# The opening of an attention and FFN kernel, rewritten chunk by chunk

## The diff under test

PE works through k and v of the first half of x chunk by chunk: chunk c of `project(0)`, then chunk c of v units 0 and 1; then two chunks of `project(1)` with v units 2 and 3; then the rest, with project(2) and project(3) after chunks 2 and 3 of v. The first halves of v's weights are loaded ahead of k's rest; the tables of the first half come ahead of x5, those of the second ahead of load 3; y comes after loads 4 and 5. q's first half is split in the opening by ACT and DVE (`FIRST_SPLITS`) and no longer by POOL. Some subtractions and additions go from DVE to POOL (`qk_low` 0, 4, 5, `rotated(5)`). The sixth rope projection is made before step 0 and not in it. `turn_p`, `scores`, `project_v`, norms and splits of step 0 stand in another order on all engines. The banks of rope units 4 and 5 and of v units 2 and 3 are exchanged. No instruction of the later steps is changed.

```diff
-    FIRST_SPLITS = [(("wk", 0, 0), slice(0, 1)), (("wk", 0, 0), slice(1, C)),
-                    (("wv", 0, 0), slice(0, C // 2)), (("wv", 0, 0), slice(C // 2, C))]
+    FIRST_SPLITS = [(("wk", 0, 0), slice(0, 1)), (("wv", 0, 0), slice(0, C // 2)),
+                    (("wk", 0, 0), slice(1, C)), (("wv", 0, 0), slice(C // 2, C)), (("wq", 0, 0), slice(0, C))]
...
-            return (ps_m[:], ps_o[:], free_bank[0], free_bank[2], ps_t[:], ps_r[:])[r]
+            return (ps_m[:], ps_o[:], free_bank[0], free_bank[2], ps_m[:], ps_o[:])[r]
...
-            return (free_bank[1], free_bank[3], ps_m[:], ps_o[:], ps_m[:])[u] if u < 5 else ps_t[:]
+            return (free_bank[1], free_bank[3], ps_t[:], ps_r[:], ps_m[:])[u] if u < 5 else ps_t[:]
...
             load_x(0)
+            sp.dma_start(stage[1][:, 0:C * D], wv[0][:, 0:C * D]).then_inc(v_chunks_in, 16)
             sp.dma_start(stage[0][:, D:C * D], wk[0][:, D:C * D]).then_inc(stage_in[0], 16)
-            for i in range(1, 4):
-                load_x(i)
-            sp.dma_start(stage[1][:, 0:C * D], wv[0][:, 0:C * D]).then_inc(v_chunks_in, 16)
+            load_x(1)
+            load_x(2)
             sp.dma_start(stage[1][:, C * D:], wv[0][:, C * D:]).then_inc(stage_in[1], 16)
+            load_x(3)
             load_x(4)
+            load_tables(0)
             load_x(5)
             load(2)
-            load_tables(0)
+            load_tables(1)
             load(3)
-            load_tables(1)

             sp.dma_start(p_flat[:, 0:2 * I * P], edges).then_inc(edges_in, 16)
+            load(4)
+            load(5)
             sp.dma_start(y[:], x.rearrange("a p e -> p a e")).then_inc(y_in, 16)
...
# POOL, opening
-            split(*split_order[2])
             rotated(0)
+            qk_low(0)
             split(*split_order[3])
...
-            for h in pool_heads(0):
-                norm(0, h)
+            norm(0, 0)
             split(*split_order[6])
+            norm(0, 1)
+            split(*split_order[7])
+            rotated(5)
+            qk_low(4)
# POOL, step 0
-                todo = split_order[7:8] + step_splits[0]
+                todo = list(step_splits[0])
+                split(*todo.pop(0))
+                qk_low(5)
                 split(*todo.pop(0))
                 for h in pool_heads(1):
                     norm(1, h)
+                rotated(first)
                 split(*todo.pop(0))
-                rotated(first)
                 qk_low(first)
...
# PE, opening
-            project(0)
-            project_v(0)
-            project_v(1)
-            project(1)
-            project(2)
-            project(3)
-            pe.wait_ge(rope_sin, 1)
-            project_v(2)
+            for c in range(C):
+                chunk_of_k(0, c)
+                chunk_of_v(0, c)
+                chunk_of_v(1, c)
+            for c in range(C // 2):
+                chunk_of_k(1, c)
+                chunk_of_v(2, c)
+                chunk_of_v(3, c)
+            for c in range(C // 2, C):
+                chunk_of_k(1, c)
+            for half in range(2):
+                for u in (2, 3):
+                    chunk_of_v(u, C // 2 + half)
+                project(2 + half)
             scores(0, 0)
             scores(0, 1)
             project(4)
             scores(0, 2)
             scores(0, 3)
             project(5)
-            pe.wait_ge(rope_sin, 2)
-            project_v(3)
+            project(step_rope(0, 0))
...
# PE, step 0
                 turn_p(0, 1)
-                project(first)
                 times_v(0, 0)
+                scores(1, 2)
                 turn_p(0, 2)
-                scores(1, 2)
                 times_v(0, 1)
+                project_v(value)
                 turn_p(0, 3)
-                project_v(value)
                 times_v(0, 2)
+                scores(1, 3)
                 turn_p(0, 4)
                 times_v(0, 3)
-                scores(1, 3)
...
# DVE, step 0
                 p_low(0, 0)
-                qk_low(4)
-                rotated(5)
                 mask_max(1, 0)
                 p_low(0, 1)
                 mask_max(1, 1)
-                qk_low(5)
                 invert(1, 0)
                 p_low(0, 2)
                 times_tables(step_rope(0, 0))
                 invert(1, 1)
                 mask_max(1, 2)
+                v_low(step_value(0))
                 p_low(0, 3)
                 turn_blocks(1, 0)
+                mask_max(1, 3)
                 p_low(0, 4)
                 turn_blocks(1, 1)
-                v_low(step_value(0))
                 invert(1, 2)
                 p_low(0, 5)
-                mask_max(1, 3)
                 invert(1, 3)
+                turn_blocks(1, 2)
                 p_low(0, 6)
                 times_tables(step_rope(0, 1))
-                turn_blocks(1, 2)
                 turn_blocks(1, 3)
```

More of the change, by code:

```diff
@@ L671, in project @@
                 bank = rope_bank(r)
-                if r >= len(start_rope):
+                if r > len(start_rope):
                     pe.wait_ge(rope_sin, r)
+                elif r == len(start_rope):
+                    pe.wait_ge(v_split, 4)
+                elif r >= 4:
+                    pe.wait_ge(rope_sin, r - 3)
                 if what == "k":
-                    if r:
-                        pe.wait_ge(*split_done(("wk", n, 0)))
+                    pe.wait_ge(*split_done(("wk", n, 0)))
                     for c in range(C):
[L679 to L683, removed]
                         cut = slice(half * BANK, (half + 1) * BANK)
@@ L754, in turn_p @@
                 if k == 0:
-                    pe.wait_ge(rope_sin, 5)
+                    pe.wait_ge(v_split, 3)
                 elif is_light(s) and t == 0:
@@ L780, in out_free @@
                     pe.wait_ge(v_split, 4 * (s // 4 + 1))
+                if s == 0:
+                    pe.wait_ge(rope_sin, len(start_rope))
                 if s == STEPS - 1:
@@ L936, in _ @@
             project(5)
-            pe.wait_ge(rope_sin, 2)
-            project_v(3)
+            project(step_rope(0, 0))
             pe.wait_ge(built, IDENT_BUILT)
             def first_step():
-                first, value, second = step_rope(0, 0), step_value(0), step_rope(0, 1)
+                value, second = step_value(0), step_rope(0, 1)
                 turn_p(0, 0)
@@ L1240, in _ @@
                 norm(0, h)
-            qk_high(4)
-            v_high(3)
             def first_step():
                 first, value = step_rope(0, 0), step_value(0)
-                todo = split_order[7:8] + step_splits[0]
+                todo = list(step_splits[0])
                 p_high(0, 0)
+                qk_high(4)
+                split_high(*todo.pop(0))
+                p_high(0, 1)
+                exp(1, 0)
+                p_high(0, 2)
                 qk_high(5)
-                p_high(0, 1)
                 split_high(*todo.pop(0))
-                exp(1, 0)
                 exp(1, 1)
-                p_high(0, 2)
+                v_high(value)
                 p_high(0, 3)
+                p_high(0, 4)
                 split_high(*todo.pop(0))
                 exp(1, 2)
-                p_high(0, 4)
-                v_high(value)
+                qk_high(first)
                 p_high(0, 5)
-                qk_high(first)
-                split_high(*todo.pop(0))
                 exp(1, 3)
-                for w in todo:
-                    split_high(*w)
+                norm(1, 2)
                 p_high(0, 6)
-                norm(1, 2)
                 norm(1, 3)
@@ L1597, in _ @@
             weights_low(1)
-            for i in range(1, 4):
-                x_low(i)
             weights_low(2)
+            x_low(1)
+            x_low(2)
             weights_low(3)
+            x_low(3)
             x_low(4)
+            dve.wait_ge(tables_in[0], 32)
+            times_tables(0)
             x_low(5)
             v_low(0)
-            dve.wait_ge(tables_in[0], 32)
-            times_tables(0)
             v_low(1)
+            weights_low(4)
             dve.wait_ge(tables_in[1], 32)
             times_tables(1)
-            qk_low(0)
             rotated(1)
-            rope(2)
+            times_tables(2)
+            rotated(2)
             qk_low(1)
@@ L1615, in _ @@
             times_tables(3)
-            v_low(2)
+            rotated(3)
             dve.wait_ge(built, BUILT)
             mask_max(0, 0)
-            rotated(3)
+            qk_low(3)
             mask_max(0, 1)
-            qk_low(3)
+            v_low(2)
             invert(0, 0)
+            mask_max(0, 2)
+            v_low(3)
             invert(0, 1)
-            mask_max(0, 2)
             mask_max(0, 3)
+            invert(0, 2)
             times_tables(4)
-            invert(0, 2)
             invert(0, 3)
@@ L1631, in _ @@
             times_tables(5)
-            v_low(3)
             dve.wait_ge(y_in, 16)
```

39 lines of the change are left out of this document (22 added, 17 removed).

## The program it belongs to

```python
q, k, v = x @ Wq.T, x @ Wk.T, x @ Wv.T        # 32 query heads, 8 key/value heads, 128 wide
q, k = rope(q), rope(k)
s = where(|i - j| < 128, -inf, q @ k.T / sqrt(128))
x = layernorm(x + softmax(s) @ v @ Wo.T)
w = sparsemax(x @ W_router.T + b_router)      # 8 experts
x = layernorm(x + x @ W_base.T + b_base + sum_e w_e * (x @ A_e) @ B_e)
```

## The kernel as it stood

| | us |
|---|---|
| median of 3 runs (lowest, highest) | 395.15 (394.32, 396.26) |
| the profiled execution's own time | 395.41 |
| its span, slowest core | 393.6 |
| PE busy | 379.4 |
| DVE, ACT, POOL busy | 313.0, 263.7, 279.1 |

### Its profile

The page is one execution under the profiler, slowest core; times in us unless marked ns, Lnnn a source line. Parts: engine busy times, 40 slices in busy tenths (PEclk is TensorE's granted clock), DMA queues, the critical chain, the costliest instruction groups (busy, mean ns, idle before and its releaser), DMA issues.

```text
span 393.6 us, 6128 instructions; the slowest of 8 cores (390.5 to 393.6 us)
## 1 busy us (share of the span) xinstructions
PE 379.4 (96%) x2111; PEld 325.2 (83%) x2111; DVE 313.0 (80%) x570; ACT 263.7 (67%) x424; POOL 279.1 (71%) x241
## 2 busy tenths in 40 slices
PE   8879999999999999999999999999899999999995
PEld 3779899896888988898988888898788877887895
DVE  2589897879797979798897979798788958675644
ACT  3623856775867869594959686776859487776321
POOL 2081746868797988976898879776887976878700
PEclk9999999999999999999999999999999999999999
DMA  6961112565737283836556473726475550330001
GB/s 146 300 220 56 57 47 89 163 166 139 188 95 176 96 211 107 211 111 156 139 152 168 124 204 97 164 93 158 129 181 167 150 118 0 135 108 0 2 0 55
DMA packets 19167, 49.96 MB, mean 127 GB/s; under 512 B 4416, under 2 KB 4928, under 8 KB 19136
## 3 DMA queue, kind: packets, MB, share of 16 engines
q1 hardware_dynamic: 19136, 49.57, 46.4%
HBM read 27.01 MB, written 0.52 MB: 70 GB/s over the span
## 4 chain that ended last, share of the span: by engine, by line
PE 38%; SPq 15%; DVE 15%; ACT 9%; POOL 8%; DMA 8%; issue 6%; ACTq 0%
SPq L419 15%; DVE p L1498 4%; PE ps_s L664 4%; PE ps_s L666 4%; PE ps_s L665 4%; DVE p_lo L1502 4%; DMA p<-p 3%; DMA sin_sb<-in_sinT 3%; ACT p L1127 3%; POOL p_lo L515 3%; ACT pM_hi L1150 3%; PE ps_t L769 2%; PE ps_r L664 2%; PE ps_r L666 2%; PE ps_r L665 2%
## 5 line engine op out<-in xcount | busy, mean ns | idle before, releaser
L1127 ACT ACTIVATE p<-p,neg_max 128x896 f32<-128x896 f32 x64 | 66.6, 1041 | 25.8 <-DVE neg_max L1483 25.6
L515 POOL TENSOR_TENSOR p_lo<-p,pM_hi 128x512 fp32r<-128x512 f32 x48 | 66.5, 1404 | 16.7 <-ACT pM_hi L1150 16.5
L1498 DVE STREAM_TRANSPOSE p<-p 128x896 f32<-128x896 f32 x48 | 51.8, 1094 | 2.8 <-ACT p L1133 2.4
L1480 DVE CUSTOM_DVE_ANT_0 p<-ps_s,mask 128x896 f32<-128x896 f32 x48 | 51.9, 1082 | 2.0 <-PE ps_s L666 1.8
L1133 ACT ACTIVATE p<-p,row_inv 128x896 f32<-128x896 f32 x52 | 52.5, 1037 | 1.5 <-DVE row_inv L1488 1.5
L1150 ACT CAST pM_hi<-p 128x512 fp32r<-128x512 f32 x84 | 47.3, 613 | 5.3 <-DMA p<-p 5.3
L664 PE MATMUL ps_s<-k_hi,q_hi 128*128 128x448 f32 (+2 forms) x128 | 47.9, 374 | 0.0
L665 PE MATMUL ps_s<-k_lo,q_hi 128*128 128x448 f32 (+2 forms) x128 | 47.3, 369 | 0.0
L666 PE MATMUL ps_s<-k_hi,q_lo 128*128 128x448 f32 (+2 forms) x128 | 47.2, 369 | 0.0
L491 POOL TENSOR_TENSOR rope_a<-rope_a,rope_s 128x512 f32<-128x512 f32 x27 | 37.2, 1377 | 12.1 <-DVE rope_s L1434 12.1
L1502 DVE TENSOR_TENSOR p_lo<-p,pM_hi 128x512 fp32r<-128x512 f32 x36 | 42.4, 1181 | 3.8 <-ACT pM_hi L1150 3.8
(11 more groups left out here) (300 smaller groups left out, 1153.5 us busy)
## 6 DMA issues: line engine op xcount, KB each, us to landing
p<-p SPq DMA_DIRECT2D x192, 112.0 KB, 2.3
stage<-in_wq SPq DMA_DIRECT2D x18, 512.0 KB, 3.4
stage<-in_wo SPq DMA_DIRECT2D x16, 512.0 KB, 3.8
stage<-in_wk SPq DMA_DIRECT2D x8, 256.0 KB, 3.1
stage<-in_wv SPq DMA_DIRECT2D x4, 512.0 KB, 3.6
p<-in_xT SPq DMA_DIRECT2D x4, 256.0 KB, 6.4
p<-in_xT SPq DMA_DIRECT2D x2, 512.0 KB, 9.3
stage<-in_wv SPq DMA_DIRECT2D x2, 256.0 KB, 8.1
```

Of the source, the lines that this page charges most:

```text
L515: nc.gpsimd.tensor_tensor(raw_tile(s, t, p_lo), raw_tile(s, t), high_tile(t).bitcast(F32), ALU.subtract).then_inc(pM_split, 1)
L1127: nc.scalar.activation(row(s, h), row(s, h), ACT.Exp, bias=neg_max[:, s % 2, h:h + 1], scale=SCALE, accum_out=row_sum[:, s % 2, h:h + 1]). ...
L1480: nc.vector.tensor_tensor_reduce(row(s, h), *tiles, 1.0, MASKED, ALU.add, ALU.max, row_max[:, j, h:h + 1]).then_inc(masked, 1)
L1498: nc.vector.transpose(row(s, h), row(s, h)).then_inc(blocks_turned, 1)
```

## A guess before measuring

TensorE, busy 96% of the span, was taken as the bound. Core 0's sum (-5.5 +0.75 +0.9 +1.8 -1.0 = -3.05) gave span 390.5; core 4, then slowest at 391.0, plus 1.8 gave 392.8 us, range 391.0 to 394.9.

## On the chip

About level: a run takes 0.31% less time than it did.

| | before | after |
|---|---|---|
| median of 10 runs each (lowest, highest), us | 394.7 (394.32, 396.26) | 393.56 (393.02, 394.46) |
| ratio, 95% interval | | 0.9969 [0.9957, 0.9982] |
| profiled execution: own time, slowest span | 395.41, 393.6 | 393.02, 391.1 |
| T, first turn of step 0, mean of the 8 cores | 46.49 | 47.00 |
| T to the end of step 1 (first score matmul of step 3), mean | 47.33 | 45.62 |

The change makes the kernel 0.3% faster, 1.1 us: real, and inside the 0.5% that the forecast set as the limit of "no change".

What follows compares the result with a forecast made beforehand.

Steps and rivals of the forecast that it cites:

- the forecast's mark: PE's first wait for p_lo in step 1, forecast at 89.5 to 90.5 us instead of 93.35 on core 0.
- The sum for core 4: Whole kernel on core 4: opening and step 1 gains less new waits, 0.6 to 1.1 us less, span 391.0 to 391.5.
- The x1 wait of 0.75 us: Opening, core 0: PE finishes chunk 0 before x1's low part is ready, a new wait of 0.75 us.
- rival E's mechanism: Opening: x5 lands late and PE waits 3.5 us, with the clock falling 1.5 more; 397.8 us, chance 0.07.
- scores(0,1): End of the opening: PE waits for the bank behind DVE's three rope operations, a new wait of 0.9 us.
- The slack of 0.1 to 0.4 us for the last norm: Before the first turn: step 0's last norm is ready barely in time, 0.1 to 0.4 us ahead of PE.
- The wait of 1.8 us: Step 0: PE waits for DVE's low part of tile 4, queued behind DVE and POOL work, a new 1.8 us.
- B: Step 0: POOL runs its queue earlier and the new wait of 1.8 us does not arise; 391.2 us, chance 0.17.
- D: Step 0: POOL and DVE collide, POOL pieces slow down, PE waits 3.7 us instead of 1.8; 394.7 us, chance 0.10.
- Step 1: The chain of turned tiles is 2.7 us ahead of PE, so the 0.82 us p_lo wait goes (1.0 with pitch).
- The clock (C): Slowest core: a wait of 0.9 to 1.8 us is followed by the half clock, costing 1.5 us; 394.3 us, chance 0.16.
- A: Whole kernel: the forecast itself, 392.8 us (391.9 to 393.9), chance 0.50.

Runs made afterwards that it cites:

- m1: The changed kernel, but in step 1 ACT casts its two moved tiles ahead of norm(2,2); one run, 392.79 us.
- g1: The changed kernel with the tables loaded where they were before the change, behind load 2 and load 3; ratio 1.0031 to the kernel before.
- k1: The changed kernel, but project(4) between scores(0,0) and scores(0,1), with ACT's high part of its weights ahead of qk_high(2); ratio 0.9971 to the kernel before.
- o1: The changed opening alone, with step 0 as before and the sixth rope projection back behind the second turn; ratio 1.004 to the kernel before.
- l1: The changed kernel with the first half of v's weights loaded behind x3, as before the change; median 396.56 us, ratio 1.0063 to the kernel before.

## Looking back

### Why the prediction came out as it did

**The size, first.** The forecast said 2.35 us under the median; measured are 1.14. Of the 1.2 us between them, 0.45 lies in the start (the median of the three runs before was 395.15, that of ten is 394.7) and 0.76 in the end: 393.56 where 392.8 was forecast. The likeliest outcome by its chances, a gain of over 0.5%, did not come.

By its own sum, the slowest core was to have a span of 391.0, and it has 391.1, but that agreement is luck. The 391.0 was core 4's. Core 4 has its p_lo wait in step 1, the forecast's mark, at 89.78, near the 89.9 to 90.4 of the sum; but from there to its end it took 299.6 us, where 301.1 had been carried over from the execution before, though nothing is changed there. The slowest is core 2, with its mark at 91.03 and not at 89.5 to 90.5: it waited 1.61 us for x0 and began at 9.59, where it had begun at 8.70.

The step that failed is the choice of core. The sum starts from an execution of 395.41, 0.7 above the median of ten, whose slowest core had lost 3.5 us to q's low part (the 2.05 us wait and the clock behind it). The forecast took the removal of these, with the quiet core 4 as what is left, for the gain of the kernel. The other seven cores had lost 0 to 1.9 us to that wait and kept their clock behind it. The sum for core 4 (0.6 to 1.1 us less) was the better forecast for a median.

Nor is a slowest core that has fallen to the half clock an accident that the change takes away. It is the usual case, before and after. Core 6 of the kernel before fell too, from 11.0 to 14.5 us, at a wait of 0.84 us that followed one of 1.00 us:

```profile
9.31 0.47 PE L664 MATMUL ps_m<-x_hi,wk_hi 128*128 128x512 f32 x1 [1.00 <-DVE x_lo L1405]
...
11.10 0.80 PE L664 MATMUL ps_m<-x_hi,wk_hi 128*128 128x512 f32 x1 [0.84 <-DVE x_lo L1405]
```

In the profiled executions here (without m1's), each of the 25 cores with a mean granted clock of 0.996 or less had such a stretch, and none of the 71 at 0.997 or more had one in its first 100 us. By this mark, the slowest core had fallen in 35 of the 62 executions of the kernel before that count in the ratios of the experiments, and in 7 of the 10 of the changed kernel (0.992 to 0.996). The profiled one of the changed kernel, the fastest of the 10 with 0.999 on its slowest core, is one of the other three. Where these cores fell is not known, as only one execution has a trace.

**The opening.** Right in its mechanism: from 11 us to the scores no idle over 0.5 us but one of core 0, no half clock, T at 46.58 on core 0 where 47.2 was forecast, and 46.45 on core 4. The x1 wait of 0.75 us (core 0) did not come, only core 6 waited for x1 (0.38 us); instead x0, v's first weights or x5 were late, on other cores. x5 is the one I had given 2 us of cover. On core 0 it was cast at 19.45, and the low part is ready at 21.8:

```profile
19.45 1.05 ACT L1189 CAST x_hi<-p 128x1024 fp32r<-128x1024 f32 x1 [3.00 <-DMA p<-in_xT]
```

```profile
21.91 0.47 PE L670 MATMUL ps_o<-x_hi,wk_hi 128*128 128x512 f32 x1 [1.11 <-DVE x_lo L1435]
```

The cast started 1.45 us later than that place in the loads had given, and PE was there at 20.8 instead of 22.3, as it had started 1.0 us earlier and had not waited for x1. This is rival E's mechanism, with 1.11 us on one core and not 3.5: core 0 still ended first. That what DVE has ahead of x_lo counts as well, which E left out, only g1 showed.

**scores(0,1).** 0.55 to 0.58 us on seven cores instead of 0.9, and 0.81 on one, while before it was 0.51 to 0.53 on seven. So it is hardly a new loss, and mis-sized by 0.3.

**T.** The slack of 0.1 to 0.4 us for the last norm fits: one core waits 0.28 us, and in k1, where PE comes earlier, all wait 0.31 to 0.35.

**Step 0.** The wait of 1.8 us came as 1.65, with its chain as forecast. POOL's norm(1,0) ends at 59.6, T + 11.9 (forecast 11.85), DVE's low part of tile 4 at 62.58, T + 14.9 (14.75):

```profile
58.61 2.03 POOL L513 TENSOR_SCALAR p<-p,row_inv 128x896 f32<-128x896 f32 x2
```

```profile
59.69 1.11 DVE L1528 STREAM_TRANSPOSE p<-p 128x896 f32<-128x896 f32 x1
60.72 1.05 DVE L1510 CUSTOM_DVE_ANT_0 p<-ps_s,mask 128x896 f32<-128x896 f32 x1
61.71 0.08 DVE L1510 DVE_READ_ACCUMULATOR2_ANT row_max<- 128x1 f32 x1
61.83 0.15 DVE L1513 TENSOR_SCALAR neg_max<-row_max 128x1 f32<-128x1 f32 x1
61.90 0.68 DVE L1523 TENSOR_TENSOR pM_hi<-ps_t,pM_hi 128x512 fp32r<-128x512 f32 x1
```

So B is out. Nor did POOL slow down there (its pieces took 1.31 us), so D is out. In the opening the two do hinder each other: on core 1 of the changed kernel an x_lo of DVE took 2.18 us beside POOL's rotated(0), where others took 1.23. The Trainium skill (GPSIMD Engine Reference, Specifications) says that the SBUF interfaces are shared with VectorE, with contention for DVE instructions with two SBUF inputs. The trace agrees, as x_lo has two such inputs and took 2.18 us. Step 0 shows that it need not cost anything.

**Step 1** failed. The chain was to be 2.7 us ahead of PE and the wait of 0.82 us gone; it is 0.32 on seven cores. Two things were missed. ACT's cast of the first moved tile stands behind norm(2,2), which waits for DVE:

```profile
84.27 1.05 ACT L1163 ACTIVATE p<-p,row_inv 128x896 f32<-128x896 f32 x1 [0.43 <-DVE row_inv L1518]
85.22 1.12 ACT L1180 CAST pM_hi<-p 128x512 fp32r<-128x512 f32 x2
86.25 1.04 ACT L1163 ACTIVATE p<-p,row_inv 128x896 f32<-128x896 f32 x1
```

It starts 2.26 us ahead of PE's first high product, not 2.7. And the p_lo that PE wants is not this tile's but DVE's second one, behind two block turns:

```profile
86.38 1.38 DVE L1532 TENSOR_TENSOR p_lo<-p,pM_hi 128x512 fp32r<-128x512 f32 x1 [1.07 <-ACT pM_hi L1180]
87.68 2.09 DVE L1528 STREAM_TRANSPOSE p<-p 128x896 f32<-128x896 f32 x2
89.70 1.27 DVE L1532 TENSOR_TENSOR p_lo<-p,pM_hi 128x512 fp32r<-128x512 f32 x1
```

It ends 5.75 us after the cast began, while PE wants it 3.23 us after its first high product. So 2.5 us of lead are needed for no wait, not zero; with 2.26 a wait of 0.26 us follows, and 0.32 is what the row has. m1 shows that making this lead only hands the wait to POOL's last tile.

**The clock (C)**, given a chance of 0.16, did not fall in the changed kernel's profiled execution, but it is not out: k1's core 0 fell at the same 1.64 us wait of step 0 and took 47.29 us from T to the end of step 1, where the others took some 45.73, and the mean clocks above say that the slowest core had fallen in most other executions of the changed kernel. Their median time is 393.79, that of the three others 393.27. So A and C both seem to be part of what was measured; that it was at the waits which C names that the other executions fell is not shown.

### What to carry to other kernels

Sum against the core that is typical, over all cores and more than one run if there are any, before taking the slowest core's accidents as what a change removes: in this kernel the slowest of the eight had such an accident in more than half of the executions, before the change and after it, whichever core it was. A piece of work that is finished early is worth something only if the engine has other work up to the point that holds it: here the sixth projection ahead of T, half a v projection between two turns. And when a load or a wait is moved, ask what stands behind the waiting instruction on its engine; for a chain with several tiles, count the lead that its later tiles need.

### What the runs showed of the hardware

The granted clock falls to 0.50 at single waits of PE, but not always at the same one. Over the profiled executions of all kernels here but m1's, of 26 waits of 1.78 to 3.33 us 20 went with a fall, and 4 of 51 waits of 1.36 to 1.73 us; of the 1.6 us waits in step 0 alone, 1 of 40. Of 74 shorter ones, of 0.80 to 1.35 us, it was one, the 0.84 us of core 6 above. The fall did not come at a fixed distance: it began between 0.6 us before PE restarted (o1, core 6) and 2.0 us behind (l1, core 4). Each stretch lasted 3.5 us and cost 1.3 to 1.7 us, but for one of 6.9 us behind two such waits close together (l1, core 4), which cost 2.5. A wait of 2.8 us therefore has a price of about 4, and one of 1.65 us a small risk beside its own length.

Where data land in the opening's burst differs by up to 2.5 us between cores of one execution (in the changed kernel the first real matmul is at 7.12 to 9.59), so the largest wait there is another on each core.
